# A graph and expert kernel on one core: in the first stage, features normed and scattered ahead of the edge counting, and the counted chunks shared out differently

### Which function is being tuned?

```python
x = x + gnn(_layernorm(x, axis=-1), node_type_19, edge_index, edge_attr_5, ...)
...
K = typed_linear(x, Wk, bk, node_type)   # x @ W[t] + b[t] for the node's type t
Q = typed_linear(x, Wq, bq, node_type)
V = typed_linear(x, Wv, bv, node_type)
...
att = seg_softmax(att, col, n)           # per target node; the same per source node
...
agg = segment_sum(res, col, n) + segment_sum(res_i, row, n)
...
x = x + ffn(_layernorm(x, axis=-1))      # top 2 of 8 experts
```

### What does the change do?

The loads of the features are issued ahead of those of the edges. VectorE computes the type placement, the norm's statistics and the normed features ahead of the casts of the edge ends; no chunk is compared ahead of the norm. Nine chunks (`BEFORE`) are counted between the two folds of the query weights, and every one of the 43 tiles carries one of the other 43 (`FROM = 0`). TensorE counts the types ahead of turning the edge rows, and ScalarE takes its square root ahead of copying these rows.

```diff
-            EARLY = 6
-            BEFORE = 20
-            FROM = 8
+            BEFORE = 9
+            FROM = 0
...
+                sp.dma_start(xn[:, 0:d.FULL, :], x[0:d.FULL * P, :].rearrange("(b p) c -> p b c", p=P)).then_inc(x_in, 16)
+                sp.dma_start(xn[0:d.TAIL, d.FULL, :], x[d.FULL * P:N, :]).then_inc(x_in, 16)
                 load_edges(ends[0][:], dst.rearrange("(n o) -> n o", o=1), e_in)
                 load_edges(ends[1][:], src.rearrange("(n o) -> n o", o=1), e_in)
-                sp.dma_start(xn[:, 0:d.FULL, :], x[0:d.FULL * P, :].rearrange("(b p) c -> p b c", p=P)).then_inc(x_in, 16)
-                sp.dma_start(xn[0:d.TAIL, d.FULL, :], x[d.FULL * P:N, :]).then_inc(x_in, 16)
...
+                dve.wait_ge(type_turned, 1)
+                link(dve.tensor_copy(type_t[:], ps_t[:, 0, 0:NB]))
...
+                dve.wait_ge(counted, 1)
+                groups.place(dve, link, ps_n, ones, lane, tile_type)
...
+                dve.wait_ge(x_in, 32)
+                layer_norm_stats(dve, var_ready, std_ready, link, xn, 1)
+                normalize(dve, xn, xn, xn_ready)
+
                 dve.wait_ge(e_in, 96)
                 for way in range(2):
                     link(dve.tensor_scalar(lo_i[:], ends[way][:], P - 1, None, ALU.bitwise_and))
...
-                for c in range(EARLY):
-                    compare(At(0, c))
-                dve.wait_ge(x_in, 32)
-                layer_norm_stats(dve, var_ready, std_ready, link, xn, 1)
-                dve.wait_ge(counted, 1)
-                groups.place(dve, link, ps_n, ones, lane, tile_type)
...
-                normalize(dve, xn, xn, xn_ready)
-
...
                         fold_q(bcat[:, 2 * PROJ:d.QKV], bq_st[:, :])
-                        for c in range(EARLY, BEFORE):
+                        for c in range(BEFORE):
                             compare(At(0, c))
...
-                walk(dve, TT, choose, 1, FROM)
+                walk(dve, TT, choose)
...
+                act.wait_ge(var_ready, 1)
+                act.activation(rstd[:], tmp_b[:], ACT.Sqrt).then_inc(std_ready, 1)
                 for n in range(NTC):
                     act.wait_ge(row_tp, n + 1)
                     act.copy(rows_sb[:, n, :], ps_row[0:TC, n % 2, 0:P]).then_inc(row_copied, 1)
-                act.wait_ge(var_ready, 1)
-                act.activation(rstd[:], tmp_b[:], ACT.Sqrt).then_inc(std_ready, 1)
...
-                walk(pe, TT, step, 1, FROM)
+                walk(pe, TT, step)
```

More of the change, by code:

```diff
@@ L461, in _ @@
                 dve.wait_ge(half_ready, 1)
[L462 to L472, removed]
                 def compare(a):
@@ L498, in _ @@
                 link(dve.tensor_copy(type_row[:], row_f[:]))
+                dve.wait_ge(x_in, 32)
+                layer_norm_stats(dve, var_ready, std_ready, link, xn, 1)
                 normalize(dve, xn, xn, xn_ready)
+                dve.wait_ge(e_in, 96)
+                for way in range(2):
+                    link(dve.tensor_scalar(lo_i[:], ends[way][:], P - 1, None, ALU.bitwise_and))
+                    link(dve.tensor_scalar(hi_i[:], ends[way][:], 7, None, ALU.arith_shift_right))
+                    if way == 0:
+                        link(dve.tensor_copy(erec[:, 0:EC, 4], lo_i[:]))
+                    link(dve.tensor_copy(lo_f[:, :, way, :], lo_i[:].rearrange("p (n j) -> p n j", j=C)))
+                    dve.tensor_copy(hi_f[:, :, way, :], hi_i[:].rearrange("p (n j) -> p n j", j=C)).then_inc(lanes_ready, 1)
+                    dve.wait_ge(lanes_ready, way + 1)
+                dve.tensor_copy(erec[:, 0:EC, 0], ends[1][:])
+                link(dve.tensor_copy(erec[:, 0:EC, 5], ends[0][:]))
                 def fold_q(wt, wst):
@@ L616, in _ @@
                 pe.transpose(ps_t[:, 0, 0:NB], type_f[:], ident[0:NB, 0:NB]).then_inc(type_turned, 1)
+                pe.wait_ge(is_ready, 1)
+                pe.matmul(ps_n[:, 0, 0:NB * T], before[:], is_type[:].rearrange("p b t -> p (b t)"), start=True, stop=True)
+                pe.matmul(ps_n[:, 1, 0:NB * T], ones[:], is_type[:].rearrange("p b t -> p (b t)"), start=True, stop=True).then_inc(counted, 1)
                 pe.wait_ge(lanes_ready, 2)
@@ L622, in _ @@
                     pe.transpose(ps_row[0:TC, n % 2, 0:P], lo_flat[:, n * TC:(n + 1) * TC], ident[:]).then_inc(row_tp, 1)
-                pe.wait_ge(is_ready, 1)
-                pe.matmul(ps_n[:, 0, 0:NB * T], before[:], is_type[:].rearrange("p b t -> p (b t)"), start=True, stop=True)
-                pe.matmul(ps_n[:, 1, 0:NB * T], ones[:], is_type[:].rearrange("p b t -> p (b t)"), start=True, stop=True).then_inc(counted, 1)
                 pe.wait_ge(half_ready, 1)
```

### Where does the old version spend its time?

How to read it: one execution, slowest core, us unless ns; L and a number is a source line. 1 busy time by engine, 2 the same in 40 slices (tenths; PEclk the granted TensorE clock), 3 DMA queues, 4 the chain that set the end, 5 groups by cost and what they waited for, 6 DMA issues and landing times. The chain is left out here.

```text
span 3770.2 us, 61256 instructions
## 1 busy us (share of the span) xinstructions
PE 2508.4 (67%) x12402; PEld 1476.5 (39%) x12403; DVE 2127.7 (56%) x4800; ACT 1268.1 (34%) x4787; POOL 1767.7 (47%) x1834
## 2 busy tenths in 40 slices
PE   3983666662666666666666488886888265089995
PEld 2442544440222222222222343345333134089994
DVE  9663766651555555555555677777777538322223
ACT  0222433331332333332333156653666111033331
POOL 3006777774777777777777323321333632511110
PEclk6895555555777887787787589996999695599997
DMA  8239111112666676676667257742666862355555
GB/s 272 87 102 308 65 53 53 53 37 83 209 201 206 208 214 205 201 214 206 205 205 206 63 145 182 179 127 73 173 172 173 273 204 68 135 179 181 181 181 176
DMA packets 460406, 608.56 MB, mean 161 GB/s; under 512 B 106626, under 2 KB 394758, under 8 KB 459831
## 3 DMA queue, kind: packets, MB, share of 16 engines
q1 hardware_dynamic: 366498, 378.96, 32.7%
q0 software_dynamic: 76096, 211.88, 19.2%
q10 hardware_dynamic: 17748, 16.97, 1.5%
HBM read 422.37 MB, written 185.20 MB: 161 GB/s over the span
## 5 line engine op out<-in xcount | busy, mean ns | idle before, releaser
L1474 PE MATMUL ps_key<-xn,key_hot 128*128 128x260 f32 x1760 | 584.7, 433 | 88.2 <-DVE acc L1451 69.4
L1202 PE MATMUL ps_dst<-wide,node_hot 128*128 x880 | 607.1, 854 | 10.8 <-ACT xn L1143 10.7
L1014 POOL DMA_INDIRECT messages_to_src<-xn,slot_st x440 | 428.7, 974 | 220.9 <-issue 142.7
L1004 POOL DMA_INDIRECT kv<-node_rows,row_st x440 | 421.4, 958 | 145.4 <-issue 133.4
L753 POOL DMA_INDIRECT edge_records<-rec_st,place x416 | 405.3, 974 | 129.9 <-issue 125.6
L1451 DVE TENSOR_TENSOR acc<-acc,ps_key 128x260 f32 x880 | 374.1, 425 | 157.1 <-PE ps_key L1474 104.9
L1474 PEld LDWEIGHTS ps_key<-xn,key_hot 128*128 128x128 f32 x1760 | 266.4, 189 | 406.2 <-DVE acc L1451 296.8
L1202 PEld LDWEIGHTS ps_dst<-wide,node_hot 128*128 128x128 f32 x880 | 234.6, 280 | 373.6 <-issue 373.6
L1143 ACT COPY xn<-ps_dst 128x384 f32<-128x384 f32 x220 | 105.4, 479 | 761.9 <-DVE prod L1075 761.9
L1065 DVE TENSOR_TENSOR ps_dst<-ps_dst,emb 128x128 f32<-128x128 f32 x220 | 64.9, 295 | 489.1 <-PE ps_dst L1202 488.5
L1188 PE MATMUL ps_rt<-ident,rec_group 128*32 128x128 f32 x110 | 33.7, 306 | 428.6 <-ACT rec_group L1107 419.5
(11 more groups left out here) (387 smaller groups left out, 5060.4 us busy)
## 6 DMA issues: line engine op xcount, KB each, us to landing
w<-in_L_ffn_W SPq DMA_DIRECT2D x57, 1024.0 KB
messages_to_dst<-kv SPq DMA_DIRECT2D x110, 512.0 KB, 4.1
xn<-messages_to_dst SPq DMA_DIRECT2D x110, 512.0 KB, 3.8
xn<-messages_to_src SPq DMA_DIRECT2D x110, 512.0 KB, 3.6
lo_row<-lo_rows SPq DMA_DIRECT2D x52, 512.0 KB
rel_row<-rel_rows SPq DMA_DIRECT2D x110, 128.0 KB, 4.5
kvq_by_type<-qkv SPq DMA_DIRECT2D x43, 252.0 KB, 2.0
w<-in_L_ffn_W SPq DMA_DIRECT2D x1, 8192.0 KB
```

The costliest lines, as they stand in the source:

```text
L1004: pool.indirect_dma_start(kv[:, s, g, 0:ROW], None, kvq_dram[:, :], bass.IndirectOffsetOnAxis(ap=row_st[:, s, g:g + 1], axis=0)).then_inc( ...
L1014: pool.indirect_dma_start(to_src_dram[:, :], bass.IndirectOffsetOnAxis(ap=slot_st[:, s, g:g + 1], axis=0), msg[:, s, g, :], None).then_inc ...
L1202: last = pe.matmul(ps_dst[:, g, 0:ROW], node_hot[:, h, g, :], tab[:, ds(at[g], 1), :].rearrange("p o c -> p (o c)"), start=True, stop=True)
L1474: pe.matmul(ps_key[:, g, 0:d.MSG], key_hot[:, a.slot(2), g, :], ring[:, a.slot(4), g, :], start=True, stop=True).then_inc(summed, 1)
```

### What were the times without the change?

| What | Value |
|---|---|
| median of 3 runs | 3777.8 us (3774.9 to 3779.64) |
| the profiled execution's own time | 3772.03 us |
| its span | 3770.2 us |
| VectorE busy in 50 to 100 us | 49.43 us |
| VectorE busy in 150 to 200 us | 38.91 us |
| TensorE busy in 50 to 100, 150 to 200 us | 21.84, 48.99 us |
| granted TensorE clock in the same two | 0.50, 1.00 |
| DMA engines' traffic in 0 to 50, 50 to 100 us | 327, 186 GB/s |

### What was predicted before the run?

VectorE was taken to bound the work ahead of the tiles. The terms -29.5 + 3.9 + 13.0 + 1 = -11.6 us, passed on whole to later stages, gave 3766 us, range 3757 to 3775.

### Did it help?

About level: a run takes 0.46% less time than it did.

The changed kernel took 3760.01 us (median of 5 runs, 3754.02 to 3767.27), against 3777.8 us before. The ratio is 0.9954 with a 95% interval of 0.9941 to 0.9967, so it is faster by 17.4 us, between 12.5 and 22.3. The profiled execution of the changed kernel is the longest of its five, 3767.27 us with a span of 3765.4 us. So the spans of the two profiles lie only 4.8 us apart. The first stage shows the change; what the later stages do with it is a matter for the experiments.

What follows compares the result with a forecast made beforehand.

Steps and rivals of the forecast that it cites:

- The start of the tiles: First stage, ahead of the tiles: VectorE sets the start, which comes about 25.6 us earlier, near 82 instead of 107.49.
- waiting for the type counts: Ahead of the tiles: two type-count matmuls, no longer hidden behind early comparisons, leave VectorE idle for about 3.9 us.
- The price beside the tiles: First stage: eleven tiles get a chunk, adding 13.0 us; the first tiles at a low clock add an estimated 1 us.
- the extra microsecond for the low clock: First tiles: they run at a low clock and now carry a chunk too, an estimated 1 us more.
- The end of the stage: End of first stage: gathers wait for the last stored tile; the final count stays beside the gathers.
- The rest of the kernel: Later stages, code unchanged: the first stage's sum of -11.6 us is passed on whole.
- The nodes: First stage: scatter begins some 16 to 17 us sooner, nodes readable near 74, still ahead of the tiles.
- The zero fill and the second half of the query weights: First stage: these must land by about 38 and 78 us.

### Why was the prediction right?

The main cause of the measured gain is that eleven chunks of edge counting left the stretch in which VectorE alone set the pace, and that the scatter was moved forward enough to let the tiles use it. The tiles started 25.73 us sooner, took 10.62 us longer, and the second stage began 14.72 us sooner. Neither part does this by itself: the new order alone (20 chunks ahead of the tiles as before) began the second stage 1.25 us later than before and took 1.0011 of its time, the new split alone (scatter as late as before) began it 2.67 us sooner and took 0.9995, which cannot be told from 1. The two together took 0.9954. The changed kernel with its start put back by about 15 us, by memsets that nothing needed, lost all of the gain (1.0004). Each ratio is against the kernel before timed beside it, whose median was 3777.8 us beside the changed kernel and 3771.86 us beside these three.

Point by point:

- **The start of the tiles.** The forecast was that VectorE sets it, that eleven chunks at 2.68 us come out and 3.9 us of waiting for the type counts comes in, 25.6 us in sum. It measured 25.73. In the timeline VectorE's new wait is 3.62 us, so this term was right nearly to its digits. The Trainium skill, "VectorE: DVE Perf Modes", section "The perf-mode tier table", gives 2293 ns to an fp32 `tensor_tensor` over 2048 elements, and none of its faster modes to that operation on such data; the comparisons here, of 128x2048, took 2.28 us, and the trace agrees. They took 2.28 us ahead of the tiles (at 70.34) and 2.27 and 2.29 us beside them (at 84.83 and 89.70), so what a chunk costs VectorE was the same in both places, and only what runs beside it can be chosen.
- **The price beside the tiles.** This is the term that was mis-sized. The forecast was 13.0 us for eleven tiles with a chunk more, and 1 us for the first tiles at the low clock; 10.62 us was measured. Two things were off. The last tile's count comes behind its projection (they start at 253.68 and 252.75), and the prediction itself put that count off the path; so ten of the eleven could delay the last stored tile, and 1.2 us was counted for nothing. And the extra microsecond for the low clock, for which no row stood, did not come. From the first to the fourth projection it took 12.26 us before (5.47, 4.01 and 2.78) and 15.15 us in the changed kernel (7.28, 4.10 and 3.77), so 2.89 us more, where the forecast had three chunks and that microsecond, 4.5 us. In both kernels the matmuls reached their shorter times within the second projection (see the rows below), so only the first chunk was counted at the low clock. That makes 1.2 + 1.6 of the 3.4 us between forecast and measurement. The other 0.6 us is in the later tiles: the next five, bare before, took 5.96 us more (5.9 in the forecast), the 32 that carry a chunk in both kernels 0.21 us less, and the last two steps 2.00 us more (2.4 in the forecast).

The first projections of the kernel before, and then those of the changed kernel (the fourth ones at 120.80 and 97.94):

```profile
108.54 3.30 PE L653 MATMUL ps_qkv<-wide,x_t 128*128 x4 [1.37 <-ACT x_t L594]
...
114.01 2.86 PE L653 MATMUL ps_qkv<-wide,x_t 128*128 x4
...
118.02 1.64 PE L653 MATMUL ps_qkv<-wide,x_t 128*128 x4
```

```profile
82.79 3.30 PE L650 MATMUL ps_qkv<-wide,x_t 128*128 x4 [1.34 <-ACT x_t L591]
...
90.07 1.96 PE L650 MATMUL ps_qkv<-wide,x_t 128*128 x4
...
94.17 1.64 PE L650 MATMUL ps_qkv<-wide,x_t 128*128 x4
```

- **The end of the stage.** The forecast was that the gathers wait for the last stored tile, and that the final count stays beside them. They did, and from the first gather to the second stage's first load it took 44.34 us against 43.95. The forecast took that as unchanged.
- **The rest of the kernel.** The forecast was that later stages pass the gain on whole. With the start put back by 15 us the second stage began 0.22 us from where it was before and the kernel took 1.0004 of the time before, interval 0.9994 to 1.0013, so a further gain of over 2.3 us is excluded, though a loss of up to 4.9 us is not. The median fell by 17.8 us, 3.1 us more than the first stage gave, but the interval of 12.5 to 22.3 us holds 14.7, and the changed kernel with its edge loads again ahead of the feature loads took 0.9962 with the same start of the second stage within 0.6 us. Medians of different hours do not settle 3 us: that of the kernel before was 3777.8, 3771.86 and 3774.22 us at three times.
- **The nodes.** The forecast had them readable near 74 us and was too early by 3.5 us; the loads went out at 77.49. The scatter began 17.3 us sooner, but its last transfer landed later after its issue. The transposes followed at 80.33 without waiting for data, so this cost nothing, but it used most of what was left. The zero fill and the second half of the query weights, which the forecast wanted by about 38 and 78 us, held nothing up: the first scatter, at 37.98, had waited for VectorE's normed features, and the second fold began at 78.38 without a wait.

The forecast of 3766 us and the measured 3760.01 differ by 6 us; 3.1 us of this is the first stage (14.7 us gained, 11.6 forecast), and the remainder is less than the spread of single runs.

### What carries over to other kernels?

Work that is hidden beside another engine is cheap and the same work ahead of it is dear: a chunk cost 2.68 us where VectorE set the pace and 1.15 us beside tiles on which TensorE was already busy. Before work is moved out of a start-up stretch, look for the next thing that can hold the start, here the scattered nodes, and move that as well; one of the two alone brought the end of the stage forward by 3 us or not at all. When single runs differ by 13 us and a change is worth 15, take the gain from a stage boundary in the profile, and test with a plain delay whether the later stages add something of their own.

### What did the runs show of the hardware?

**The scatters landed late while other loads kept the DMA engines full.** Before, the node loads went out 2.4 us after the last scatter was issued (87.74 to 90.16). In the changed kernel it was 7.15 us (70.34 to 77.49). Busy time by stretch of the changed kernel, columns as above; the last two numbers are the DMA share and GB/s:

```profile
70.00:72.00 2.00, 1.52 (x15) 1.52 (x16) 2.00 (x2) 0.00 (x0) 1.00 (x2) 0.50 1.00 316
72.00:74.00 2.00, 1.20 (x13) 0.93 (x11) 2.00 (x3) 0.00 (x0) 0.00 (x0) 0.50 1.01 292
74.00:76.00 2.00, 1.20 (x12) 0.93 (x11) 2.00 (x3) 0.00 (x0) 0.00 (x0) 0.50 0.29 95
76.00:78.00 2.00, 1.72 (x16) 1.45 (x14) 2.00 (x2) 0.00 (x0) 0.00 (x0) 0.50 0.06 25
```

The DMA engines were full until about 74 and then nearly empty, and the wait for the scatters ended at 77.49. In the kernel before, their share was 0.22 and 0.37 in the last 4 us ahead of the node loads. With the start put back by 15 us it was 3.69 us from the last issue (85.16) to the loads (88.85). Among the loads issued ahead of that stretch are the second half of the query weights (at 53.51) and the edge attributes (from 63.49), for which ScalarE waited until 78.38. The other kernels with the early scatter, the one with the old split of the chunks and the one with its edge loads first, had 6.77 us (70.40 to 77.17) and 6.62 us (70.35 to 76.97) with full engines until about 73; the one with the old order and the new split had 2.43 us (88.76 to 91.19) with a share of 0.32 and 0.23. That engines kept full by other loads cause the delay fits all six profiles, but no run changed those loads alone.

**The clock column can be wrong where a profile has no earlier clock record.** This is the stretch from 50 to 100 us of the kernel with the order alone changed, columns as above:

```profile
50.00:100.00 50.00, 32.52 (x264) 26.92 (x265) 49.64 (x42) 5.61 (x11) 16.48 (x17) 1.00 0.55 185
```

It states a granted clock of 1.00. Yet the 16 matmuls of a chunk took 1.88 us there, as they did in the changed kernel where 0.50 is shown, and not 1.07 us as where 1.00 is shown there. The first clock record of this profile is the rise, 115.4 us behind the first instruction, and the view gives the time ahead of it as full speed. This also lifts the mean over the span, 0.778 in this profile and 0.767 to 0.769 in the five others. The Trainium skill, "TensorE: Matmul & The Clock Gate", section "Seeing it yourself", warns that the clock events of a trace have been seen to be unreliable; here the durations decide. In that kernel TensorE counted chunk after chunk from 57 us until the tiles, and its first projections lay 4.44, 2.78 and 2.78 us apart, where those of the kernel before, whose 14 chunks began only at 69 us, lay 5.47, 4.01 and 2.78 us apart. That is 2.3 us less at the first tiles. The last two matmuls of the first projection took 1.00 us in that kernel and 1.83 us in the five others. The Trainium skill, "TensorE: Matmul & The Clock Gate", section "What's actually happening", says that the low state is the default, that activity releases it, and that the moment of the rise varies from run to run. The rows agree with the first two: 1.88 us for a chunk ahead of the tiles and 1.07 us once TensorE was busy with them. One profile of each kernel cannot tell the variation from an effect of the earlier counting, so the cause of the 2.3 us stays open.

**The pass over the edges differed between profiles, in code that no kernel changed.** It took 1292.9 to 1304.0 us in the six profiles. These are the first and last start of its gathers in the changed kernel (durations in ns as lowest, median and highest, then first and last start in us):

```profile
L1001 POOL DMA_INDIRECT kv<-node_rows,row_st x440: 942/949/1028, 887.0 to 2081.7; - x147
```

Before, they ran from 900.3 to 2087.0. So the changed kernel began this pass 13.3 us sooner and ended it only 5.3 us sooner, in this one profile, which is the longest of its five runs. Over 950 to 2050 us the granted clock was 0.79 before and 0.78 after. The two profiles with the earliest start have the two longest passes. But the changed kernel with its start put back, whose pass began at 899.8, took 1296.5 us, 3.6 us more than the kernel before, whose pass began at nearly the same time; whether the start has a part in the length stays open.
